# Context rows multiplied by the difference weights early, Gelu written twice by ScalarE, and the expert table read entry by entry

**Profile.** The page is one execution under the profiler, slowest core; times in us unless marked ns, Lnnn a source line. Parts: engine busy times, 40 slices in busy tenths (PEclk is TensorE's granted clock), DMA queues, the critical chain, the costliest instruction groups (busy, mean ns, idle before and its releaser), DMA issues.

```text
span 1252.1 us, 19793 instructions
## 1 busy us (share of the span) xinstructions
PE 903.3 (72%) x6393; PEld 566.3 (45%) x6393; DVE 746.7 (60%) x1868; ACT 465.6 (37%) x1029; POOL 275.7 (22%) x244
## 2 busy tenths in 40 slices
PE   4865767867755419999999366688989877843983
PEld 2442444644524317877786242223333232322662
DVE  3365375665687736666665347587666846253655
ACT  3241233413222424444443221346564656421321
POOL 0303141503331113434432001000000000001552
PEclk9886888869878659999999686688997986665997
DMA  9620003001151631111111983244072013140225
GB/s 297 218 88 17 0 1 85 18 1 34 51 135 40 199 122 33 51 49 53 45 53 31 235 158 66 37 71 80 7 119 51 3 51 118 67 135 26 69 69 169
DMA packets 69504, 98.58 MB, mean 79 GB/s; under 512 B 6529, under 2 KB 56961, under 8 KB 66977
## 3 DMA queue, kind: packets, MB, share of 16 engines
q1 hardware_dynamic: 59808, 62.18, 17.8%
q0 software_dynamic: 9600, 35.14, 11.0%
HBM read 70.10 MB, written 27.13 MB: 78 GB/s over the span
## 4 chain that ended last, share of the span: by engine, by line
PE 52%; DVE 25%; DMA 8%; ACT 7%; issue 6%; POOL 1%; SPq 0%; DVEq 0%; ACTq 0%; POOLq 0%
PE pb L945 10%; PE pb L961 6%; DVE MX L1869 5%; PE pb L1042 4%; PE pb L726 3%; PE pb L962 3%; PE pb L797 3%; PE pb L1064 3%; PE pb L748 2%; DMA xr<-rows,gi 2%; PE pb L1020 2%; PE pb L817 2%; PE pb L762 2%; PE pb L778 2%; PE pb L847 2%
## 5 line engine op out<-in xcount | busy, mean ns | idle before, releaser
L945 PE MATMUL pb<-xt,w1h 128*128 128x128 f16 x1616 | 158.5, 223 | 39.6 <-issue 39.6
L1294 ACT ACTIVATE m<-pb,b1m 128x128 f32<-128x128 f32 x404 | 115.6, 368 | 189.6 <-PE pb L945 186.5
L1351 ACT ACTIVATE EX<-pb 128x512 f32<-128x512 f32 x256 | 137.1, 597 | 119.6 <-PE pb L1064 118.8
L1869 DVE TENSOR_REDUCE MX<-pb 128x2 f32<-128x1024 f32 x128 | 150.8, 1218 | 49.6 <-PE pb L1020 49.1
L945 PEld LDWEIGHTS pb<-xt,w1h 128*128 x1616 | 122.1, 100 | 76.1 <-issue 40.7
L961 PE MATMUL pb<-w,mh 128*128 x404 | 149.8, 381 | 4.5 <-DVE ml L1785 4.1
L945 PE MATMUL pb<-xt,w1l 128*128 128x128 f16 x808 | 113.9, 223 | 0.0
L962 PE MATMUL pb<-w,ml 128*128 x404 | 110.4, 273 | 0.0
L2080 POOL DMA_INDIRECT outs<-ob,di x62 | 61.5, 992 | 209.2 <-DVE ob L1798 209.2
L1020 PE MATMUL pb<-KS,QS 48*128 48x512 f32 x256 | 71.2, 542 | 23.9 <-DVE MX L1869 13.3
L1064 PE MATMUL pb<-QS,KS 49*128 49x512 f32 x256 | 78.4, 523 | 12.9 <-issue 7.2
(11 more groups left out here) (306 smaller groups left out, 1588.0 us busy)
## 6 DMA issues: line engine op xcount, KB each, us to landing
SR<-in_w1m SPq DMA_DIRECT2D x20, 512.0 KB, 4.4
SR<-in_w2m SPq DMA_DIRECT2D x13, 512.0 KB, 5.9
GB<-outs SPq DMA_DIRECT2D x12, 512.0 KB, 6.3
KS<-kd SPq DMA_DIRECT2D x48, 128.0 KB, 6.7
QS<-qd POOLq DMA_DIRECT2D x24, 256.0 KB, 9.6
SRW<-in_w2m SPq DMA_DIRECT2D x11, 512.0 KB, 4.7
kd<-KHL POOLq DMA_DIRECT2D x8, 512.0 KB, 4.2
vd<-VAB POOLq DMA_DIRECT2D x4, 1024.0 KB, 4.2
```

Source lines behind the costliest of these rows:

```text
L945: ins = pe.matmul(k.ap[:, h4 * TOK:(h4 + 1) * TOK], wt[:, bass.ds(regs[j], 128)], M.xt[j % 2][:, xc, :], start=i == 0, stop=i == 5)
L1294: ins = act.activation(M.m32[x % 2][:, h4, :], k.ap[:, h4 * TOK:(h4 + 1) * TOK], M.func, bias=M.b1[:, bass.ds(reg + 4 * g + h4, 1)], scale ...
L1351: act.activation(EX[m % len(EX)][:, i, :], k.ap, ACT.Exp, scale=0.25).then_inc(k.out, 1)
L1869: v.tensor_reduce(mx[:, t, 2 * s:2 * s + 2], k.ap.rearrange("p (j n) -> p j n", j=2), AX.X, ALU.max).then_inc(k.out, 1)
```

**Starting point.**

| what | before |
|---|---|
| median of 3 runs | 1246.66 us (1240.71 to 1256.48) |
| the profiled execution | 1253.93 us, its span in the trace 1252.1 us |
| busy share of the span: PE, DVE, ACT, POOL | 72%, 60%, 37%, 22% |
| chain that ended last, by engine | PE 52%, DVE 25%, DMA 8%, ACT 7%, issue 6% |
| first layer with the gates and routing of the first mixture | about 0 to 457 us of the span |
| experts of the first mixture | about 466 to 760 us |
| experts of the second mixture | about 1150 to 1252 us |

**Computes.**

```python
# layer 0; v = ctx (4 x 512 x 256), q = layernorm(x)
attn = softmax(-sid / 16)                        # from tanh, log and a 512 x 512 product
attn_feat = einsum('bnm,bmd->bnd', attn, v)
f_diff = (v - attn_feat) @ W_diff.T + b_diff + q
h = layernorm(f_diff, ln_g, ln_b)
mlp = gelu(h @ W1.T + b1) @ W2.T + b2            # 256 -> 1024 -> 256
x = x + layernorm(mlp + f_diff, ln_g, ln_b)
# mixtures: top-k of 8 experts by a gate; each token through W1[e], an activation, W2[e]
```

**Change tried.** The context rows are multiplied by the weights of the difference once per block, beside the key and value projections (`kv`), and kept in four buffers VW with a column of -1. The attention weights then multiply VW in place of the context, and f_diff is that product over its row sum, added to q, VW and the bias; GpSimd adds VW to q ahead of it. The intermediate UB, its transposes, their read-out UT and the product with WdT leave `rest`. ScalarE writes Gelu twice from PSUM, once in f32 and once in f16, and four f32 buffers stand where there were two; VectorE's cast goes. The gate preparations of blocks 0 to 2 become one stream; its steps are spread as 13 in round 2, 13 in round 3, and the rest beside the last MLP (VW0 and VW1 lie where that stage keeps its rows, so it does not begin before round 2). TensorE reads two table entries before the first tile and the others one tile at a time, and ScalarE and VectorE read one entry ahead. One staging buffer of the weight splits goes.

```diff
@@ -27,6 +27,8 @@
...
+PRES = 0, 0, 13, 13
+RP = 3
...
-        CT = [MZ(f"CT{i}", 128, 4, D + 1) for i in range(2)]
-        UB = [MZ(f"UB{i}", 128, D) for i in range(2)]
-        UT = [MZ(f"UT{i}", 128, 2, 128) for i in range(2)]
+        CT = MZ("CT", 128, 4, D)
+        vz = Zone(nc, SZ.start, 16 * K)
+        VW = [z(f"VW{i}", 128, 4, D + 1) for i, z in enumerate((vz, vz, MZ, MZ))]
...
-        G32 = [MZ(f"G32_{i}", 128, S) for i in range(2)]
+        G32 = [MZ(f"G32_{i}", 128, S) for i in range(4)]
...
-        SR = [FZ(f"SR{i}", 128, CH) for i in range(4)]
+        SR = [FZ(f"SR{i}", 128, CH) for i in range(3)]
...
-                ("T", [0, 1], 14 * NB), ("S", [2, 3, 4], 14 * NB), ("Y", [5, 6, 7], 23 * NB + 3),
+                ("T", [0, 1], 10 * NB), ("S", [2, 3, 4], 14 * NB), ("Y", [5, 6, 7], 23 * NB + 3),
...
@@ -371,6 +373,11 @@
...
+        def entry(engine, table, j, top):
+
+            return nc.values_load(table[0:1, j:j + 1].bitcast(I32), engines=[engine], min_val=0, max_val=top,
+                                  skip_runtime_bounds_check_because="the routing clamps each entry to the last expert")
...
+            pres = chain(*[p["moe_pre"](b) for b in range(NB - 1)])
+            last = p["moe_pre"](NB - 1)
             for b in range(NB):
                 if b == 2:
                     next(sp1)
                 weave(chain(p["pre"](b + 1), p["s_exp"](b + 1)) if b + 1 < NB else None, p["rest"](b),
-                      p["mlp"](b - 1) if b else kvs, None if b else sp0, p["moe_pre"](b - 2) if b >= 2 else None,
-                      islice(sp1, 16) if b == 3 else None)
+                      p["mlp"](b - 1) if b else kvs, None if b else sp0, islice(pres, PRES[b]), islice(sp1, 16) if b == 3 else None)
                 if b == 0:
                     p["tables"]()
-            m2 = p["moe_pre"](NB - 2)
-            beside(p["mlp"](NB - 1), (m2, 1.4), (sp1, 1.3), drain=False)
+            beside(p["mlp"](NB - 1), (pres, 2.0), (sp1, 1.3), drain=False)
             sp1 = chain(sp1, p["split"]("p"))
-            beside(p["moe_pre"](NB - 1), (m2, 1.0), (islice(sp1, 16), 1.0), drain=False)
+            beside(last, (pres, 1.0), (islice(sp1, 16), 1.0), drain=False)
             p["route"](R0)
             ex = p["experts"](E0)
...
+                load("wa", WdT[:, :, :], a["WdT"])
...
+                if b:
+                    w.wait_ge(sem("tanh"), b)
+                load("c", CT[:, :, :], cv[b])
...
@@ -752,33 +759,17 @@
...
             def rest(b):
                 w.wait_ge(*et[b].ev)
-                w.wait_ge(sem("d_wa"), 16)
-                w.wait_ge(sem("neg"), 2)
-                us = []
+                w.wait_ge(sem("neg"), 4)
+                w.wait_ge(*vw_done[b])
                 for t in range(4):
                     k = Y.take()
                     w.wait_ge(*k.before)
                     for mc in range(4):
-                        ins = pe.matmul(k.ap[:, 0:D + 1], ET[b % 2][:, mc, t * 128:(t + 1) * 128], CT[b % 2][:, mc, :], start=mc == 0, stop=mc == 3)
+                        ins = pe.matmul(k.ap[:, 0:D + 1], ET[b % 2][:, mc, t * 128:(t + 1) * 128], VW[b][:, mc, :], start=mc == 0, stop=mc == 3)
                     ins.then_inc(k.full, 1)
-                    us.append(k)
                     if t % 2 == 1:
                         yield
-                        for tt in (t - 1, t):
-                            kt = T.take()
-                            w.wait_ge(*kt.before)
-                            w.wait_ge(*us[tt].ev)
-                            for c in range(2):
-                                ins = pe.transpose(kt.ap[:, c * 128:(c + 1) * 128], UB[tt % 2][:, c * 128:(c + 1) * 128], ident[:, :])
-                            ins.then_inc(kt.full, 1)
-                            ky = Y.take()
-                            w.wait_ge(*ky.before)
-                            w.wait_ge(*kt.ev)
-                            for c in range(2):
-                                ins = pe.matmul(ky.ap[:, 0:D], UT[tt % 2][:, c, :], WdT[:, c, :], start=c == 0, stop=c == 1)
-                            ins.then_inc(ky.full, 1)
-                            yield
-                yield
+                yield from pause(RP)
                 w.wait_ge(sem("z"), b + 1)
                 for c in range(2):
                     transpose4(T, [UZ[:, t, c * 128:(c + 1) * 128] for t in range(4)])
...
+                w.wait_ge(sem("d_wa"), 16)
+                for t in range(4):
+                    k = Y.take()
+                    w.wait_ge(*k.before)
+                    for kk in range(2):
+                        ins = pe.matmul(k.ap[:, 0:D], KVC[b % 2][:, kk, t * 128:(t + 1) * 128], WdT[:, kk, :], start=kk == 0, stop=kk == 1)
+                    ins.then_inc(k.full, 1)
+                    yield
+                vw_done[b] = k.ev
                 for t in range(4):
                     k = Y.take()
                     w.wait_ge(*k.before)
@@ -966,13 +966,15 @@
 
                 kx = {j: load(j) for j in range(2)}
                 w.wait_ge(*te_at[L])
-                regs = [pe.value_load(M.te[0][0:1, j:j + 1].bitcast(I32), min_val=0, max_val=(E - 1) * 128) for j in range(M.n)]
+                regs = {j: entry(mybir.EngineType.PE, M.te[0], j, (E - 1) * 128) for j in range(2)}
                 yield
                 lag = LAG[L]
                 for j in range(M.n + lag):
                     ups = up(j) if j < M.n else nothing()
                     downs = down(j - lag) if j >= lag else nothing()
                     next(ups, None)
+                    if j + 2 < M.n:
+                        regs[j + 2] = entry(mybir.EngineType.PE, M.te[0], j + 2, (E - 1) * 128)
                     weave(ups, downs)
                     if j + 2 < M.n:
                         kx[j + 2] = load(j + 2)
...
             def rest(b):
-                for t in range(4):
-                    Y.take()
-                    if t % 2 == 1:
-                        yield
-                        for tt in (t - 1, t):
-                            read_out(T, UT[tt % 2][:, :, :], view=lambda x: x[:, 0:256].rearrange("p (c n) -> p c n", c=2))
-                            Y.take()
-                            yield
-                yield
+                Y.skip(4)
+                yield from pause(2 + RP)
                 T.skip(2)
...
                 for hc in range(8):
-                    w.wait_ge(sem("g_lo"), max(8 * b + hc - 1, 0))
-                    read_out(Sx, G32[hc % 2][:, :], ACT.Gelu, bias=pp[:, 4 + hc:5 + hc], scale=1.0 / WS)
+                    k = Sx.take()
+                    w.wait_ge(*k.mm)
+                    w.wait_ge(sem("g_lo"), max(8 * b + hc - 3, 0))
+                    for dst in (G32[hc % 4][:, :], GT[hc][:, 0, :]):
+                        ins = act.activation(dst, k.ap, ACT.Gelu, bias=pp[:, 4 + hc:5 + hc], scale=1.0 / WS)
+                    ins.then_inc(k.out, 1)
                     yield
...
                 for t in range(4):
-                    Y.take()
-                    yield
+                    read_out(Y, VW[b][:, t, 0:D], view=lambda x: x[:, 0:D])
+                    yield
+                Y.skip(4)
+                yield from pause(4)
...
+                following = entry(mybir.EngineType.Activation, M.te[1], 0, (E - 1) * hc_n)
                 for j in range(M.n):
-                    reg = act.value_load(M.te[1][0:1, j:j + 1].bitcast(I32), min_val=0, max_val=(E - 1) * hc_n)
+                    reg = following
+                    if j + 1 < M.n:
+                        following = entry(mybir.EngineType.Activation, M.te[1], j + 1, (E - 1) * hc_n)
...
@@ -1499,23 +1503,17 @@
                     w.wait_ge(*k.mm)
                     v.reciprocal(rinv[i][:, t:t + 1], k.ap[:, D:D + 1]).then_inc(*c.up("v"))
                     w.wait_ge(*c.last)
-                    v.scalar_tensor_tensor(out=UB[t % 2][:, :], in0=k.ap[:, 0:D], scalar=rinv[i][:, t:t + 1], in1=CT[i][:, t, 0:D],
+                    v.scalar_tensor_tensor(out=q[:, t, :], in0=k.ap[:, 0:D], scalar=rinv[i][:, t:t + 1], in1=q[:, t, :],
                                            op0=ALU.mult, op1=ALU.add).then_inc(k.out, 1)
-                    if t % 2 == 1:
+                    f_done[t] = k.ev
+                    if t == 1:
                         yield
-                        for tt in (t - 1, t):
-                            T.take()
-                            ky = Y.take()
-                            w.wait_ge(*ky.mm)
-                            v.tensor_tensor(q[:, tt, :], ky.ap[:, 0:D], q[:, tt, :], ALU.add).then_inc(ky.out, 1)
-                            f_done[tt] = ky.ev
-                            yield
                 sc = ln_stats([q[:, t, :] for t in range(4)], lnq[i], [f_done[t] for t in range(4)])
                 w.wait_ge(sem("h_lo"), b)
                 for t in range(4):
                     ins = v.tensor_scalar(z[:, t, :], q[:, t, :], *sc[t], ALU.subtract, ALU.mult)
```

(62 more changed lines are left out.)

**Outcome.** Faster: a run takes 5.8% less time than it did.

| what | before | after |
|---|---|---|
| median | 1245.17 us, 4 runs (1240.71 to 1256.48) | 1178.20 us, 4 runs (1168.82 to 1183.07) |
| ratio, 95% interval | | 0.9423 [0.9376, 0.9469] |
| span of the profiled execution | 1252.1 us | 1180.7 us |

The kernel became 67.0 us faster by the medians (the median before has one run more than in the table further up). The two profiled executions differ by 71.4 us, and their stretches say where that lies. The borders are read from the timelines: the end of TensorE's last gather transposes ahead of each mixture (the first expert matmul less the idle time shown before it), and the first fetch of expert outputs after it. By that border the experts of the first mixture end at 691 us of the kernel before, not at 760 as in the table further up.

The account below looks back on a forecast made before the run. First-layer rounds were held bound by two chains in one program order, attention's rest and the MLP's Gelu steps, with no engine full. Sum: 31 + 20 - 6 = 45, from 1246.7 to about 1201 us; 8 in 10 between 1172 and 1232.

Parts of the forecast that it names:

- a shorter path in the first layer: First layer's rounds: transposes, read-out and dependent product leave the chain, 44 us less 13 coming back, leaving 31 us.
- register reads ahead of the mixtures: Start of both mixtures: TensorE waits 9.86 and 11.98 us for register reads; two reads up front save 20 us.
- the reads between matmuls: Expert tiles: later reads sit between matmuls of a busy TensorE; if half show, they give back 6 us.
- my 44 us over four rounds: First layer: 12 us saved in each of rounds 1 to 3, and 8 in round 0, which has no MLP.
- The step about the Gelu: First layer's MLP: with four Gelu buffers a step goes from about 3.6 us to GpSimd's 1.4 us.
- three losses: First layer: gate preparation beside the last MLP, GpSimd's pass over Q slowing VectorE, ScalarE's second Gelu; 13 us in all.
- only fill gaps: First layer: matmuls taken out of the chain move to the projections, where they fill gaps; no separate size given.
- The strongest case against it: Loop reads empty TensorE's pipeline 0.4 us each (20 us), crowded gate stage costs 30 us: about 1252 us.

**Why the prediction was right, and where its sum was off.**

I forecast 1201 us within 1172 to 1232, by three terms: 31 us net from a shorter path in the first layer, 20 us from register reads ahead of the mixtures, and 6 us given back by the reads between matmuls. The kernel took 1178.2 us against 1245.2, ratio 0.9423 [0.9376, 0.9469]. Direction and range held; the gain was 67 us where 45 were forecast. That the sum came so near is in part luck: the shorter path was put 35 us too low and what comes back of it 21 us too low, and these two work against each other.

**The main cause is that the product with the difference weights left the dependent chain of each block.** With that product moved ahead alone, Gelu, register reads and gate order as before, the kernel took 1208.5 us against 1243.1, 34.6 us of the 67. The register reads come next, with 29.6 us. From the first attention product of a block to its normalized sum it takes 16.8, 16.7, 19.8 and 19.8 us in that kernel, and 16.8, 17.7, 19.7 and 18.9 with the full change, where it was 31.1, 40.9, 37.8 and 35.2. TensorE no longer stands at that product until ScalarE has read the transposed rows: 23.5 us of such waits in all became 0.7. This is the mechanism forecast. I forecast 17 us in place of 29.6 from that product to the statistics in round 3, and 12.4 us were measured; my 44 us over four rounds were 71.9 to the normalized sum, to which 7.0 us come because the first attention product starts earlier (54.85 instead of 61.80).

**The step about the Gelu failed.** I said that an MLP step took 3.6 us because of the two Gelu buffers and would take 1.4 us with four. (The 1.4 is GpSimd's mean of 1366 ns for one piece; no row that I named shows the 3.6, and on the chain of round 3 the steps came 3.5 to 5.8 us apart.) In the kernel before, ScalarE waited 90.7 us for TensorE ahead of its Gelu and only 5.7 us for a buffer. With the new Gelu and the old product the steps still came 4.1 us apart in round 2, and the path from product to statistics was 31.3 us. With the new product and the old Gelu the path was as short as with both. The steps had been held by the waits of the other block's product on the same engine. A step that is slow between the parts of another chain says nothing of its own pace. With the product gone the buffers begin to matter: with the old Gelu ScalarE waited 35.5 us for them. The Gelu halves are worth 5.1 us by the medians (1183.7 us with them as before, intervals touching) and 10.6 us in the first layer of the profiles.

**What comes back was sized too low, and only part of it lies where I put it.** I put 13 us on three losses: gate preparation moved beside the last MLP, GpSimd's added pass over Q, and ScalarE's second Gelu. Of the 71.9 + 7.0 us, 45.1 are left at the layer's last rows, so 34 us came back. From the normalized sum to the next attention product it is 7.5 us longer in round 0 (30.9, now 38.3), 9.1 in round 1 (29.8, now 38.8), and as long as before in round 2; from block 3's sum to the last rows it is 17.2 us longer (86.3, now 103.5).

In round 0, where no Gelu runs, the moved product does not only fill gaps, as I had said it would: four steps of it stand on the chain between block 1's transposes and its scores (start us, duration us, engine, line, count, of the kernel after), and steps of the other projections behind them.

```profile
95.04 0.86 PE pb L822 x4
...
96.35 0.86 PE pb L822 x4
...
97.65 0.86 PE pb L822 x4
...
100.32 0.86 PE pb L822 x4
```

In round 1 the timeline of the kernel after shows how time comes back (start us, duration us, engine, line; idle before and what ended it in brackets):

```profile
133.11 1.28 ACT L1172 ACT_TABLE_LOAD   x1
...
134.41 2.07 ACT L1172 ACTIVATE LQ<-TQ,r 128x256 f32<-128x256 f32 x4
...
136.38 2.06 ACT L1172 ACTIVATE LC<-TC,r 128x256 f32<-128x256 f32 x4
...
138.46 1.28 ACT L1205 ACT_TABLE_LOAD   x1
...
141.10 2.31 POOL L2026 TENSOR_TENSOR GT<-G,GT 128x512 f16<-128x512 f32 x2 [3.96 <-ACT GT L1205]
...
144.39 0.42 DVE L1540 SCALAR_TENSOR_TENSOR Q<-pb,Q 128x256 f32<-128x256 f32 x1 [10.71 <-PE pb L798]
...
144.73 3.31 DVE L1484 TENSOR_SCALAR TQ<-TQ,r 128x256 f32<-128x256 f32 x2
```

The next block's logarithms (L1172) stand on ScalarE between the last Gelu steps, with a table load on either side; the Gelu halves of GpSimd wait for them, TensorE's second MLP product (L798) for these, and VectorE 10.7 us for that product (L1540). The next block's pass over TQ, whose input was ready at 138.4, stands behind it in VectorE's program. Before the change the same logarithms and loads ran too, but from 158.64 to 165.27, while the block still waited for its sum, which was done at 164.62; the shorter path leaves them behind the sum. This is read from the traces; no run moved the logarithms. The time from the normalized sum to the next block's difference, the subtraction that ends VectorE's passes over TQ and TC, grew from 18.6 to 27.7 us in round 1 and from 22.4 to 33.7 us in round 2, where the gate steps that left the round make up for it. The Trainium skill, "TensorE: Matmul & The Clock Gate", section "Architectural detail: the array is 16× 32×32, not 1× 128×128", says that ScalarE and VectorE run their queues as strict FIFOs; the 10.7 us agree. The Trainium skill, "ScalarE: Activation LUTs", section "What ACT_TABLE_LOAD costs", gives about 1283 ns for a table load; the rows have 1.28 us.

Of the three losses, the gate steps moved beside the last MLP are not shown to cost anything net: with their old order the kernel took 1171.5 us, intervals overlapping, with 15.2 us less behind block 3's sum and 11.2 us more in round 2. VectorE's passes over TQ and TC, with the subtraction behind them, were busy for 35.0 us in all, where they were 38.4; from their start to their end they took 6.0 us less in round 0 and 1.6 us more in each of rounds 1 and 2, so GpSimd's added pass can have cost little there, and no run tried it alone. ScalarE's second Gelu adds 21.9 us of busy time, and moving the f16 half to it gained all the same.

**The register reads were worth twice what I put on them.** With the reads of before the changed kernel took 1208.2 us, 29.6 us more by the gains, where my sum had 20 for the waits ahead of the mixtures less 6 for reads between the matmuls, 14. The 20 came from the "issue" pieces of the chain, 9.86 and 11.98 us, but the chain enters them only at the end of the last weight split. TensorE stood 24.9 and 14.7 us. The first matmuls of a mixture need no second weight, and the first products of two tiles of the first mixture now run before that split is done: its experts gained 11.9 us of the 24.4 us of waiting removed; TensorE now waits 10.7 us behind those two tiles. The second mixture gained 16.8 us. And the reads between the matmuls cost nothing that the tiles show: from the first to the last output addition the 39 tiles of the first mixture took 208.9 us before (477.93 to 686.83) and 208.1 us after (421.15 to 629.23). Most of the 29.6 us lies in the bounds checks: with all of TensorE's reads still ahead of the first tile but unchecked, and those of ScalarE and VectorE as in the change, the kernel took 1182.8 us, 22.9 us of the 29.6 by the gains; the place adds 6.9 us in the second mixture and nothing in the first.

**The strongest case against it did not come.** It had each read in the loop emptying TensorE for 0.4 us, a price for which it named no row, and the crowded gate stage costing 30 us. The tiles show no cost of the reads. The stretch behind block 3's sum did grow, by 17.2 us, but with the gates in their old order 11.2 us more stand in round 2 instead.

The parts nearly add up: 34.6 us for the product alone, 29.6 for the reads and 5.1 for the Gelu make 69.3 us, against 67.0 measured. Each of them is uncertain by 5 us or more, so this agreement is coarse.

**What to carry to other kernels.**

When two blocks share an in-order program, look for a product whose input comes through another engine and ask whether the weights can meet the other factor earlier: the same 64 matmuls waited 23.5 us in one place and 0.7 us in the other. Count on giving part of it back: the paths became 71.9 us shorter and the layer 45.1, since work that had run during the old waits then stood behind the path. When several waits end near one another, neither the piece of the chain nor the idle time of the engine is what the wait is worth: the chain had 9.86 us, TensorE stood 24.9, and 11.9 were gained, because the weight split ended in between. Drop checks that the data make needless, and put register reads where the engine is busy: 39 reads took 24.9 us with the check and 14.1 without, and among the matmuls nothing that shows.

**What the runs showed of the hardware.**

A register read from a small on-chip table took 301 ns by its own record, and its bounds check 146 + 18 ns more; on an idle TensorE one read came to 0.64 us with the check and 0.36 us without. Placed among the matmuls of a busy TensorE, the unchecked reads left the spacing of the tiles unchanged: 208.1 us over 39 tiles, and 208.0 us with all of them ahead.

The granted TensorE clock stood at 0.50, the lower of its two levels (1.2 GHz), while TensorE waited for the reads before the first mixture, and at 0.99 in the experts behind it. In the windows of the kernel before (busy us of each engine with its instructions, then granted clock, DMA share and GB/s):

```profile
441.00:466.00 25.00, 0.45 (x5) 0.18 (x2) 11.72 (x11) 4.23 (x4) 1.89 (x2) 0.50 0.43 142
...
466.00:688.00 222.00, 217.26 (x2644) 175.28 (x2644) 140.52 (x271) 89.31 (x312) 79.35 (x76) 0.99 0.14 44
```

After the change TensorE had little work before that start too (2.8 us busy in 382 to 396, granted clock 0.50), and its first four expert matmuls take 0.61 us, as the 0.60 us before. So in the first mixture taking the wait away did not spare the slow beginning; it moved it forward, into the time in which the weight split was still running.
